# Sums of squares of q and k in 128x32 column tiles, inverse norms spread in fp32

### Which function is being tuned?

```python
def l2norm(t):
    return t / jnp.clip(jnp.linalg.norm(t, axis=-1, keepdims=True), 1e-12)
...
h = shift_token(x)
qkv = h @ wqkv
q, k, v = jnp.split(qkv, 3, axis=-1)
...
q = l2norm(q) * qs
k = l2norm(k) * ksc
q, k = rotary_xpos(q, k)
o = local_attention(q, k, v)      # windows of 64, each with the one before
```

### What does the change do?

The blocks of a chunk go in the order of four q and then four k. Their squares are kept in eight buffers, and after four blocks the sums of all four are made by four products, each into 32 rows of PSUM (a 128x32 column tile). Norms lie on all 128 rows, the group of 32 rows of each pair of heads apart. The bf16 split is left out, and the inverse norms are spread by an fp32 product of 32 rows. The inverses of the first chunk are moved to steps 12 and 13.

```diff
-ACT_NORM_AT = {8: 0, 11: 1, 12: 2}
-DVE_NORM_AT = {9: (0, 1), 10: (2, 3), 11: (4,), 12: (5,)}
+ACT_NORM_AT = 8
+DVE_NORM_AT = {9: (0, 1), 10: (2, 3)}
 QUERY_NORMS_AT = 12
-INV_AT = (13, 14, 15, 16)
+INV_AT = {12: (0, 1), 13: (2, 3)}
+SCALED_AT = {13: (0, 1), 14: (2, 3)}
...
-        heads = sb("heads", [P, BLOCKS, 3 * GRP])
-        unhead = sb("unhead", [P, BLOCKS, P], BF16)
+        heads = sb("heads", [P, 2, GRP])
+        unhead = sb("unhead", [P, P])
...
-                col = (j % 2) * INNER + (j // 2) * P
+                col = (j // PAIRS) * INNER + (j % PAIRS) * P
...
             def norms(l, st):
 
-                ch, j = st // BLOCKS, st % BLOCKS
-                pe.wait_ge(s["sq_ok"], STEPS * l + st + 3)
+                ch, kind = st // BLOCKS, st % BLOCKS // PAIRS
+                first = st - st % PAIRS
+                pe.wait_ge(s["sq_ok"], STEPS * l + first + PAIRS + 2)
                 width = CCOLS[ch][1] - CCOLS[ch][0]
-                pe.matmul(ps[0:3 * GRP, 4 + ch, 0:width], heads[:, j, :], qsq[:, st % 2, 0:width],
-                          start=(j == 0), stop=(j == BLOCKS - 1)).then_inc(s["ss_ps"], 1)
+                for hp in range(PAIRS):
+                    mm = pe.matmul(ps[hp * GRP:(hp + 1) * GRP, 4 + ch, 0:width], heads[:, kind, :],
+                                   qsq[:, (first + hp) % SQUARES, 0:width], start=(kind == 0), stop=(kind == 1),
+                                   skip_group_check=True)
+                mm.then_inc(s["ss_ps"], 1)
...
             def inverse(l, f):
 
                 ch, hp = f // PAIRS, f % PAIRS
-                pe.wait_ge(s["norm_ok"], NC2 * l + ch + 1)
+                pe.wait_ge(s["norm_min"], NC2 * l + ch + 1)
+                rows = slice(hp * GRP, (hp + 1) * GRP)
...
-                pe.matmul(ps[:, 6 + f % 2, 0:width], unhead[0:3 * GRP, 2 * hp + 1, :], nparts[0:3 * GRP, 0:width],
+                pe.matmul(ps[:, 6 + f % 2, 0:width], unhead[rows, :], ninv[rows, 0:width],
                           start=True, stop=True).then_inc(s["inv_ps"], 1)
 
             def scores(l, w):
 
                 n = NWIN * l + w
                 pe.wait_ge(s["exp_ok"], n + 1)
+                if w < 2:
+                    pe.wait_ge(s["halves_ok"], STEPS * l + STEPS - 2 + n % 2 + 3)
...
-                    if st in INV_AT:
-                        inverse(l, st - min(INV_AT))
+                    for f in INV_AT.get(st, ()):
+                        inverse(l, f)
                     for t in VALUES_AT.get(st, ()):
                         values(l, t)
-                    if st >= 1:
+                    if st and st % PAIRS == 0:
                         norms(l, st - 1)
...
-                if k == 1:
-                    act.wait_ge(s["norm_min"], K + 1)
-                    if ch:
-                        act.wait_ge(s["inv_ps"], PAIRS * (NC2 * l + 1))
-                    act.copy(nparts[rows, 0:width], ninv[rows, 0:width]).then_inc(s["norm_hi"], 1)
-                if k == 2:
-                    act.wait_ge(s["norm_rest"], K + 1)
-                    rows = slice(0, 2 * GRP)
-                    act.copy(nparts[rows, 0:width], nrest[rows, 0:width]).then_inc(s["norm_mid"], 1)
...
-                if k == 4:
-                    dve.wait_ge(s["norm_hi"], K + 1)
-                    dve.tensor_tensor(t, y, nparts[rows, 0:width], ALU.subtract).then_inc(s["norm_rest"], 1)
-                if k == 5:
-                    third = slice(GRP, 2 * GRP)
-                    dve.wait_ge(s["norm_mid"], K + 1)
-                    dve.tensor_tensor(nparts[third, 0:width], nrest[third, 0:width], nparts[third, 0:width],
-                                      ALU.subtract).then_inc(s["norm_ok"], 1)
...
                 for st in range(STEPS + 1):
-                    if st in INV_AT:
-                        scaled(l, st - min(INV_AT))
+                    for f in SCALED_AT.get(st, ()):
+                        scaled(l, f)
                     if st < STEPS:
                         halves(l, st)
-                    if st % 2:
+                    if 0 < (st - 1) % BLOCKS + 1 <= PAIRS and st:
                         second_head(l, st - 1)
```

More of the change, by code:

```diff
@@ L77 @@
 BLOCKS = 2 * PAIRS
+SQUARES = 2 * PAIRS
 STEPS = NC2 * BLOCKS
@@ L289, in adaln_block @@
         qsin = carve3(2, CW)
-        qsq = carve3(2, CW)
+        qsq = carve3(SQUARES, CW)
         ex, pT, pr = (carve3(2, BANK) for _ in range(3))
@@ L294, in adaln_block @@
         nrest = carve(CW)
-        nparts = carve(CW // 2).bitcast(BF16)
         nmax = carve3(2, PAIRS)
@@ L308, in adaln_block @@
             ident16_ok qbd_ok w0_in w1_in w0_ok w1_ok hs_ok v_ps v_ok v_moved qk_ps sq_ok ss_ps halves_ok raw_ok
-            norm_log norm_exp norm_min norm_hi norm_rest norm_mid norm_ok inv_ps qcol_ps q_ok k_ok
+            norm_log norm_exp norm_min inv_ps qcol_ps q_ok k_ok
             sim_ps max_ok exp_ok sum_ok rsum_ok prob_ok pt_ps pt_ok o_ps o_ok wo_ps attn_ok fs_ok
@@ L429, in chunk @@
                 return ap[:, first + ch * width:first + (ch + 1) * width]
-            for name in ("ss_ps", "pt_ps", "o_ps"):
+            for name in ("pt_ps", "o_ps"):
                 pe.sem_inc(s[name], 2)
@@ L617, in query_norms @@
                         mm = pe.matmul(ps[h * DH:(h + 1) * DH, 4 + ch, w % CWIN * PAIRS:(w % CWIN + 1) * PAIRS],
-                                       ninv[0:2 * BLOCKS, cols], ident[0:2 * BLOCKS, h:2 * BLOCKS:4],
+                                       ninv[:, cols], ident[:, h:P:GRP],
                                        start=True, stop=True)
@@ L861, in squares @@
                 act.wait_ge(s["qk_ps"], n + 1)
-                act.wait_ge(s["ss_ps"], n + 1)
+                if n >= SQUARES:
+                    act.wait_ge(s["ss_ps"], (n - SQUARES) // PAIRS + 1)
                 width = CCOLS[st // BLOCKS][1] - CCOLS[st // BLOCKS][0]
-                act.activation(qsq[:, st % 2, 0:width], ps[:, st % 2, 0:width], ACT.Square).then_inc(s["sq_ok"], 1)
+                act.activation(qsq[:, st % SQUARES, 0:width], ps[:, st % 2, 0:width], ACT.Square).then_inc(s["sq_ok"], 1)
             def value_copy(l, t):
@@ L869, in value_copy, with norm_roots @@
                 act.copy(vtok[:, 2 * t, :], ps[:, 6 + n % 2, :]).then_inc(s["v_ok"], 1)
-            def norm_piece(l, ch, k):
+            def norm_roots(l, ch):
                 K, width = NC2 * l + ch, CCOLS[ch][1] - CCOLS[ch][0]
[L873 to L882, removed]
-                if k == 1:
-                    act.wait_ge(s["norm_min"], K + 1)
-                    if ch:
-                        act.wait_ge(s["inv_ps"], PAIRS * (NC2 * l + 1))
-                    act.copy(nparts[rows, 0:width], ninv[rows, 0:width]).then_inc(s["norm_hi"], 1)
-                if k == 2:
-                    act.wait_ge(s["norm_rest"], K + 1)
-                    rows = slice(0, 2 * GRP)
-                    act.copy(nparts[rows, 0:width], nrest[rows, 0:width]).then_inc(s["norm_mid"], 1)
+                act.wait_ge(s["ss_ps"], 2 * (K + 1))
+                if K:
+                    act.wait_ge(s["norm_min"], K)
+                    act.wait_ge(s["qcol_ps"], K)
+                    act.wait_ge(s["inv_ps"], PAIRS * K)
+                act.activation(nlog[:, 0:width], ps[:, 4 + ch, 0:width], ACT.Ln, scale=float(2 ** NORM_SHIFT),
+                               bias=epsv[:, 2:3]).then_inc(s["norm_log"], 1)
+                act.wait_ge(s["norm_log"], K + 1)
+                act.activation(ninv[:, 0:width], nlog[:, 0:width], ACT.Exp, scale=-0.5,
+                               bias=epsv[:, 3:4]).then_inc(s["norm_exp"], 1)
             def exps(l, w):
@@ L943, in _ @@
                 for st in range(STEPS + 1):
-                    if st == min(ACT_NORM_AT):
+                    if st == ACT_NORM_AT:
                         table(act, LOG_EXP)
@@ L949, in _ @@
                         value_copy(l, t)
-                    if st in ACT_NORM_AT:
-                        norm_piece(l, 0, ACT_NORM_AT[st])
+                    if st == ACT_NORM_AT:
+                        norm_roots(l, 0)
                     if l + 1 < LAYERS and st in PREPARE_AT:
@@ L958, in _ @@
                     if g == 0:
-                        norm_piece(l, 1, 0)
-                    if g == 1:
-                        norm_piece(l, 1, 2)
+                        norm_roots(l, 1)
                     if g < NWIN:
                         exps(l, g)
-                    if g == 0:
-                        norm_piece(l, 1, 1)
                     if 2 <= g < NWIN + 2:
@@ L1196, in shift, with second_heads @@
                 dve.tensor_copy(hs[DH:P, c0:c1], hf[DH:P, c0 - 1:c1 - 1]).then_inc(s["hs_ok"], 1)
+            def second_heads(n):
+                return n // BLOCKS * PAIRS + min(n % BLOCKS, PAIRS) if n > 0 else 0
             def halves(l, st):
@@ L1200, in halves @@
                 n = STEPS * l + st
-                t = 2 * (j % 2)
+                t = 2 * (j // PAIRS)
```

(27 more changed lines are left out.)

### Where does the old version spend its time?

How to read it: one execution, slowest core, us unless ns; L and a number is a source line. 1 busy time by engine, 2 the same in 40 slices (tenths; PEclk the granted TensorE clock), 3 DMA queues, 4 the chain that set the end, 5 groups by cost and what they waited for, 6 DMA issues and landing times. The chain is left out here.

```text
span 534.6 us, 7217 instructions; the slowest of 8 cores (527.4 to 534.6 us)
## 1 busy us (share of the span) xinstructions
PE 420.9 (79%) x2142; PEld 266.0 (50%) x2142; DVE 430.0 (80%) x793; ACT 345.1 (65%) x598; POOL 355.1 (66%) x271
## 2 busy tenths in 40 slices
PE   4989338777777777777777777789997999997986
PEld 2843324444433444444433444457656777656863
DVE  1572889999999999999999999945678845587843
ACT  2105628888888888888888888841566732445831
POOL 1240669999999999999999999833542422442320
PEclk9979757999999999999999999997997997998999
DMA  6800733333333333333333332003230000030000
GB/s 177 247 1 13 234 137 128 135 126 125 119 119 119 118 129 134 127 123 120 118 119 118 127 137 93 2 0 118 99 80 0 1 1 1 1 80 0 1 2 22
DMA packets 15963, 47.46 MB, mean 89 GB/s; under 512 B 2147, under 2 KB 4886, under 8 KB 15542
## 3 DMA queue, kind: packets, MB, share of 16 engines
q1 hardware_dynamic: 15670, 46.56, 25.9%
q0 software_dynamic: 256, 0.46, 0.6%
HBM read 44.80 MB, written 0.57 MB: 85 GB/s over the span
## 5 line engine op out<-in xcount | busy, mean ns | idle before, releaser
L1433 POOL TENSOR_TENSOR arena<-arena 128x836 f32<-128x836 f32 x128 | 248.2, 1959 | 8.7 <-issue 8.7
L1153 DVE TENSOR_TENSOR_SCAN arena<-ps,arena 128x580 f32<-128x580 f32 x128 | 181.9, 1421 | 2.4
L816 ACT ACTIVATE ps<-arena 128x1024 f32<-128x1024 f32 x128 | 143.2, 1119 | 47.5 <-DVE arena L1153 32.8
L532 PE MATMUL ps<-ident,arena 128*128 128x128 f32 x512 | 82.4, 284 | 69.5 <-DVE arena L1153 53.8
L539 PE MATMUL ps<-arena,ident 128*128 128x512 f32 x256 | 132.6, 601 | 0.7 <-ACT arena L826 0.7
L532 PEld LDWEIGHTS ps<-ident,arena 128*128 128x128 f32 x512 | 54.9, 143 | 132.0 <-DVE arena L1153 105.6
L826 ACT ACTIVATE arena<-ps,arena 128x256 f32<-128x256 f32 x256 | 104.8, 460 | 1.7 <-PE ps L532 1.6
L1144 DVE SCALAR_TENSOR_TENSOR arena<-ps,arena 128x444 f32<-128x444 f32 x128 | 76.1, 595 | 0.6 <-DVE arena L1136 0.6
L1485 POOL TENSOR_TENSOR arena<-arena 128x512 f32<-128x512 f32 x18 | 19.3, 1074 | 39.3 <-DVE arena L1286 39.3
L539 PEld LDWEIGHTS ps<-arena,ident 128*128 128x128 f32 x256 | 39.2, 193 | 1.4 <-ACT arena L826 1.4
L546 PEld LDWEIGHTS ps<-arena,ident 128*128 128x128 f32 x128 | 24.2, 189 | 31.3 <-issue 23.7
(11 more groups left out here) (200 smaller groups left out, 607.2 us busy)
## 6 DMA issues: line engine op xcount, KB each, us to landing
arena<-b_rows SPq DMA_DIRECT2D x64, 512.0 KB, 3.5
arena<-c_rows SPq DMA_DIRECT2D x1, 2176.0 KB, 12.9
arena<-arena SPq DMA_DIRECT2D x4, 512.0 KB, 5.6
first_weights<-in_k_tables SPq DMA_DIRECT2D x1, 1280.0 KB
arena<-in_k_tables SPq DMA_DIRECT2D x1, 1280.0 KB
first_weights<-in_ffn_wqkv SPq DMA_DIRECT2D x1, 768.0 KB
arena<-in_ffn_wqkv SPq DMA_DIRECT2D x1, 768.0 KB
xT<-in_x SPq DMA_DIRECT2D x1, 512.0 KB, 5.8
```

The source lines that it names most:

```text
L532: mm = pe.transpose(bank[:, b * DI + m * P:b * DI + (m + 1) * P], hst[G % STATES][:, m, tokens], ident[:])
L816: act.activation(decay(m), steps[:, m, :], ACT.Exp, scale=A[:, m, G:G + 1]).then_inc(s["da_ok"], 1)
L1153: dve.tensor_tensor_scan(hst[G % STATES][:, m, :], decay(m)[:, WARM:], dBu[G % 3][:, m, WARM:], start[:, G % 2, m:m + 1], ALU.mult, ALU.ad ...
L1433: pool.tensor_tensor(dBu[G % 3][:, m, EARLY:], du[:, m, EARLY:], B_row[G % ROWS_B][:, EARLY:], ALU.mult)\
```

### How long did it take before?

| | |
|---|---|
| median of 3 runs | 538.15 us (538.05 to 539.85) |
| profiled execution | 536.55 us, span 534.6 us on its slowest core |
| spans of the eight cores | 527.4 to 534.6 us |
| TensorE busy | 420.9 us (79%) |
| VectorE busy | 430.0 us (80%) |
| ScalarE busy | 345.1 us (65%) |
| GpSimd busy | 355.1 us (66%) |

### Faster or slower?

The edit saved 1.3% of the run time.

The change made the kernel faster: 531.17 us median (530.95 to 532.28, 4 runs) against 538.11 us for the kernel before on the same chip. The ratio is 0.9868 with a 95% interval of 0.9843 to 0.9892, so 5.8 to 8.4 us are gone. The profiled execution took 530.95 us; its slowest core has a span of 529.0 us, against 534.6 us before.

What follows compares the result with a forecast made beforehand. The prediction took TensorE to bound the projection of q and k. Its terms of 1.3, 1.3 and 0.9 us sum to 3.5 us in each of two layers, 7 us, for 531.5 us (526.5 to 536.5).

Steps and rivals of the forecast that it cites:

- TensorE is the bound in the projection: Projection of q and k: TensorE limits it; eight sum-of-squares products of 260 columns and eight of 320 take 7.8 us per layer.
- Tiles overlap in part: Grouped sums of squares in the projection: eight passes take five passes' time, 2.9 us less TensorE time per layer.
- Of that, 1.3 us per layer reaches the time: Projection: of 2.9 us freed per layer, 1.3 us counts, after losses to VectorE's three operations a step and two-pass fp32 inverses.
- The earlier scalings: Before the softmax: TensorE's 1.22 us idle for the last k scaling goes as that comes earlier, about 1.3 us per layer.
- The late norms: Second half's norms: two 0.48 us VectorE operations and the ScalarE copies between them go, about 0.9 us per layer.
- the contrary case: Column tiles run serially, bursts starve VectorE, half-clock fp32 inverses delay late scores: about 541 us; chance of slower 0.08.

### Why was the prediction right in its sum, and where its terms were off?

The prediction was 531.5 us (526.5 to 536.5), and 531.17 us was measured. The main cause is the column tiles: four sums of squares take 0.58 us on TensorE instead of 1.76 us, and with the tiles alone undone the changed kernel took 538.8 and 540.0 us, above the 536.5 us of the kernel before on that chip. At a clock of 1.00 undoing them cost 7.1 us in the two second halves and the two ways into the softmax (from the last projection product to the first row maximum). In this schedule the removal of the bf16 split is a condition for it: with the split's work put back (and the scalings at their old steps, which alone gave 527.9 us) the kernel took 544.8 us.

- *TensorE is the bound in the projection, and the sums of squares are 7.8 us of it per layer.* Right: a group's 1.76 us came straight back when the tiles were undone, 2.0 us in the second half of layer 0's projection and 1.6 us on the way into the softmax.
- *Tiles overlap in part, eight passes for the time of five (1.09 us).* Mis-sized: eight passes took 0.58 us, the time of 2.7, so 5.3 us of TensorE are freed in a layer and not 2.9. The estimate leaned on 64-column products at 39 ns a pass. Those are shorter and lie in two column tiles, not four; which of the two makes them overlap less, no run shows. A group ran 1.76 / 0.58 = 3.0 times as fast. The Trainium skill (TensorE: Matmul & The Clock Gate, Part 3: Packing small matmuls) gives 2.38 times for three column tiles of 32; the four tiles in this trace are in line with it.
- *Of that, 1.3 us per layer reaches the time.* The size was about right for layer 0, by two errors that cancel: more was freed, and less of it came through. In layer 0's first half alone TensorE was freed of 2.5 us (seven single sums of 0.44 us against one group of 0.58 us), yet that half is only 0.5 us shorter at a clock of 0.82 (14.6 to 14.1 us), hardly shorter at 0.89, and the second half 0.7 us. In layer 1 more came through, about 1.8 us in the first half and 0.5 us in the second. TensorE now waits for VectorE where it had waited for nothing (0.40 us in a step of layer 0). The likely limit is the round trip over two PSUM buffers, product, square, multiplication, product; that is argued from the waits, and no run shows it. A kernel in which VectorE no longer waits for ScalarE's square would have tried it, but was not measured, since both would then read one PSUM bank at once.
- *The earlier scalings take 1.3 us off the way into the softmax.* Right in layer 0 (5.06 to 3.76 us), 1.03 us in layer 1. With the scalings put back the stretch took 5.02 us again in both layers. But the move as such did not make the kernel faster: with the scalings at their old steps it took 527.7 us beside 530.9 us on one chip, one execution each (527.6 to 528.5 us in four executions on another chip). Its second halves are 0.4 us shorter, so at like clock the move still gains 1.5 us in all; but most of its cores ran layer 1's first half in 17.3 us at a clock of 1.00, where most cores of the changed kernel took 20.3 us at 0.83. Why is open.
- *The late norms save 0.9 us per layer in the first windows.* Wrong: the nine row maxima took 20.75 us against 20.86 at the same clock. The inverse products did start 0.89 us earlier, as the sum had it, but each now has two fp32 passes, and the second pair of them took 1.17 us, with VectorE waiting 0.56 us for it; the last scaling ended 0.21 us earlier. The prediction had priced the fp32 inverse in the projection and forgotten it here.
- *The clock was only in the contrary case.* The forecast had the clock only where it named what could go wrong. It was a term of its own: layer 1's first half is 20.3 us at a granted clock of 0.83 on most cores and 17.3 us on some at 1.00, so about 3 us hang on it.

That the forecast's 7 us and the measured 6.9 us agree so closely is in part luck. At like clock the projections gave 3.0 to 3.5 us in both layers together (2.6 us forecast), the way into the softmax 2.3 us (2.6 us), the first windows 0.2 us (1.8 us), and the end of the kernel, which the forecast left alone, lost 0.36 us. The 1 to 2 us that are left lie in stretches of unlike clock.

### What carries over to other kernels?

Small independent products that each fill few rows of PSUM belong in different column tiles: here four of them took 0.58 us, where one takes 0.44 us. How much of that reaches the time depends on which engine TensorE waits for next. When one engine is relieved, look for the chain that it had covered: here two conversions and two subtractions made TensorE wait nowhere in the projection before, and put back they cost 16.9 us, the lower clock that followed the wait included. Compare stretches at like granted clock before a difference of a few us is put down to a move of work.

### What did the runs show of the hardware?

- Eight fp32 passes of 260 columns in four column tiles of 32 took 0.58 us, where two passes of one product take 0.44 us.
- Around the end of an idle wait of 1.98 us (0.6 us before to 2.2 us after) TensorE's clock fell to 1.2 GHz on six of eight cores, and the two-pass product of 320 columns that starts every 0.54 us at 2.4 GHz came every 1.20 us; on the core shown the granted clock was 0.50 from 389.5 to 403.2 us, until 1.7 us past the first row maximum. On the two cores that waited 0.28 and 0.29 us there, at a granted clock of 0.81, it did not fall.
- Identical instructions after an identical 0.80 us wait ran at different clocks on two cores of one execution (0.87 and 0.44 us for a product of 260 columns). The runs do not show what decides.
- The unchanged end of the kernel took about 18.97 us after the change and 18.62 us before, on every core; VectorE began one multiplication (of the feed-forward) 0.35 us later after the same ScalarE result. With the split's work put back it began as early as before, and the end took 18.62 us on cores at a clock of 1.00; with the tiles undone or the scalings late it took 18.97 to 19.00 us there. No cause was found.
